# Redistributing products, transposes and normalisation passes over the slots of a self-attention stage

## The chip, the cores and the metric

The kernel runs on one core of one Trainium2 chip. The metric is the device time in microseconds (us): three runs of the kernel before the change gave 3275.17, 3276.03 and 3278.54, so the median is 3276.03. Engines are named as the profile names them: PE is the matrix engine (PEld its weight loads), DVE the vector engine, ACT the scalar engine, POOL the general engine, and SP the queue that issues the transfers. Each engine works through its own list of instructions strictly in the written order, and engines wait for one another through counters (semaphores).

## The reference

The function is one decoder layer on 16 sequences of 224 tokens with 512 channels: self-attention with a rational softmax, cross-attention over 750 context rows, and a feed-forward layer with eight experts, each behind a layer norm and with a residual. The change touches the first part alone. Cut to that part:

```python
def rational_softmax(scores, eps=EPS):
    num = 0.5 * (1.0 + scores * jax.lax.rsqrt(1.0 + scores * scores))
    return num / (jnp.sum(num, axis=-1, keepdims=True) + eps)

def _L0_attn_ref(x, w_qkv, w_out, alibi_slopes):       # 16 heads of 32 channels
    qkv = jnp.transpose((x @ w_qkv.T).reshape(B, T, 3, H, D), (2, 0, 3, 1, 4))
    q, k, v = (qkv[0], qkv[1], qkv[2])
    scores = jnp.einsum('bhtd,bhsd->bhts', q, k) * scale
    scores = scores + alibi                            # -|t - s| * slope of the head
    scores = jnp.where(causal[None, None], NEG, scores)
    probs = rational_softmax(scores, EPS)
    out = jnp.einsum('bhts,bhsd->bhtd', probs, v)
    return jnp.transpose(out, (0, 2, 1, 3)).reshape(B, T, C) @ w_out.T

x = x + _L0_attn_ref(_layernorm(x), ...)
x = x + _L0_xattn_ref(_layernorm(x), ctx_768, mask, W_q, ...)   # its W_q product is made in the first stage too
x = x + _L0_ffn_ref(_layernorm(x), ...)
```

## The kernel before

The kernel has three stages, one after the other: self-attention (with the queries of the cross-attention made along the way), cross-attention with the routing, and the experts. Only the first stage is touched.

**Iterations and slots.** The first stage takes two sequences (448 tokens, held as four pieces of 112 rows) in one iteration, so it has 8 iterations, 0 to 7. Their bodies come in four kinds: "first" (0), "second" (1), "mid" (2 to 6, a loop) and "last" (7). An iteration has 8 slots, one for each pair of a sequence and a group of four heads. Slot s makes the output of the pair s and, ahead of it, the scores and numerators of the pair s+1.

**The chain of a slot.** For the pair s+1: PE `scores` (L807, L811, L815) fill four banks; ACT `roots` squares them (L641), takes the reciprocal root (L643) and squares that (L645); DVE `product_signed` (L486) multiplies scores by root, and `numerator` (L490, L493, L495) finishes the diagonal part, while ACT `off_diagonal` (L649) finishes the rest. For the pair s: PE `values` (L832, L835) sums numerators with V and with ones; ACT `reciprocal` (L653, L655); DVE `output` (L501, L502, L504) divides; ACT `hi_of_output` (L660) and DVE `lo_of_output` (L509) split the result into two halves of precision. ACT runs L660 of a pair at the head of the next slot, before the next L641.

**Units.** Between these steps lie the large products and the transposes, called units and dealt to slots by the table `PLAN` (L221). Each slot has two lists. The first list is evacuated by ACT right after `reciprocal`. Of the second list ACT evacuates the first unit before L649 and the others behind it. `Q0` to `Q3`, `K0` to `K3`, `V0` to `V3` are projections, `OUT0` to `OUT3` the output projection, `Z0` to `Z3` the cross-attention queries of an earlier iteration: 20 products, each of 12 matmuls (three for each of four channel pieces: high by high, high by low, low by high, L737). `T1c0` to `T1c3` transpose the normalised next input `x_in`, and `T2c0` to `T2c3` the normalised residual (L756). In iteration 0 no `OUT2`, `OUT3`, `Z` or `T2` unit is there, and in iteration 1 no `Z` unit. Products alternate between two banks. All transposes share one bank, `tb`: PE may start a transpose only when DVE has read the one before it out of the bank:

```python
if unit[0] == "T":
    n = transpose_number(i, kind, unit)
    ...
        pe.wait_ge(t_free, n)
```

ACT copies the high half of a transpose out of the bank (`hi_of_transpose`, L609), then DVE subtracts it to get the low half and frees the bank (`lo_of_transpose`, L481). DVE does this for a transpose of a slot's first list right behind `output` of that slot, and for one of the second list at the head of the next slot, between `lo_of_output` and `product_signed`.

**Order on PE.** In slot s PE runs the scores of pair s+1, the values of pair s, the units of the first list and those of the second. The values wait for `o_made` of the pair before (L504).

**Layer norms.** `refine` (DVE, L467 to L475) finishes the reciprocal standard deviation: of `x_in` in slot 0 and of the residual `xr` in slot 1, both between L495 and L501. Then ACT's `normalise` (L602) rewrites four pieces of 112 x 512: `x_in` in slot 1 and `xr` (into `xn2`, in tile `work`) in slot 2, both before L649. The counter `xn_made` rises at the fourth piece. SP waits for `xn_made` of the residual before it reloads `xr` (L345), and has the stores of the `Z` products (L335) queued behind that. ACT's copy of `Z2` needs the store of `Z0` to have landed, as both use one buffer. In the last iteration SP loads the first weights of the next stage behind the same wait.

Of the kernel before, what the change touches and what calls it, by code (L numbers as in the profile page):

```python
# [12 lines left out]
TPI = 4  # L13
# [113 lines left out]
def self_attention(nc, ctx, block, handover, x, w_qkvT, w_outT, w_qT, slopes, x1_dram, q2_dram):  # L127
# [14 lines left out]
    x_in = at("rows")("x_in", [R, TPI, C])  # L142
# [30 lines left out]
    xr = sb("xr", [R, TPI, C])  # L173
    work = sb("work", [128, TPI, C])
    xn2 = work[0:R]
# [32 lines left out]
    xn_made = [sem("xn_made0"), sem("xn_made1")]  # L208
# [10 lines left out]


    PLAN = {0: (["Q3", "T2c3"], ["OUT2", "OUT3"]),  # L221
            1: (["K3"], ["V2", "V3", "T1c0"]),
            2: (["Z0", "T1c1"], ["Z1"]),
            3: (["Z2", "T1c2"], []),
            4: (["Z3", "T1c3"], ["OUT0"]),
            5: (["Q0", "T2c0"], ["K0", "OUT1"]),
            6: (["Q1", "T2c1"], ["K1", "V0"]),
# [14 lines left out]
    def units(kind, s, half):  # L242

        return [u for u in (PLAN_LAST if kind == "last" else PLAN)[s][half] if u not in NOT_YET.get(kind, ())]
# [17 lines left out]
    def product_number(i, kind, unit):  # L262
        return number(PRODUCTS, i, kind, unit)
# [13 lines left out]
    def step(i, s):  # L277

        return (i, s) if s < NG else (i + 1, s - NG)

    def has_step(kind, s):
        return s < NG or kind != "last"
# [311 lines left out]
    def _(act):  # L594
        def root_of(half, n):
            act.wait_ge(mv_made[half], n * TPI + TPI)
            act.activation(rstd[half][:], mv[half][:, :, 1], ACT.Abs_reciprocal_sqrt, bias=eps[0:R, 0:1]).then_inc(root_made[half], 1)

        def normalise(half, n, src, dst):
            act.wait_ge(rstd_made[half], n + 1)  # L600
            for j in range(TPI):
                ins = act.activation(dst[:, j, :], src[:, j, :], ACT.Identity, bias=shift[half][:, j:j + 1],  # L602
                                     scale=rstd[half][:, j:j + 1])
            ins.then_inc(xn_made[half], 1)

        def hi_of_transpose(i, kind, unit):
            dst, c = (xT if unit[1] == "1" else x2T), int(unit[3])
            act.wait_ge(t_full, transpose_number(i, kind, unit) + 1)
            act.copy(dst[0][:, c, :], tb[:, 0:TOK]).then_inc(t_hi, 1)  # L609

        def evacuate(i, kind, unit):

            if unit[0] == "T":
                hi_of_transpose(i, kind, unit)
                return
            if unit[:3] == "OUT":
                return
            if unit[0] == "C":
                b = BANK[kind, unit]
                act.wait_ge(gen_full, product_number(i, kind, unit) + 1)  # L620
                act.copy(*handover.key_places(gen[b], int(unit[2]), int(unit[3]))).then_inc(gen_free[b], 1)
                return
            b, g = BANK[kind, unit], int(unit[-1])
            act.wait_ge(gen_full, product_number(i, kind, unit) + 1)
            if unit[0] == "Q":
                act.mul(qT[:, g, :], gen[b][:, 0:TOK], D1 ** -0.5).then_inc(gen_free[b], 1)
            elif unit[0] == "K":
                act.copy(kT[:, g, :], gen[b][:, 0:TOK]).then_inc(gen_free[b], 1)
            elif unit[0] == "V":
                act.copy(v[:, g, :], gen[b][0:R, :]).then_inc(gen_free[b], 1)  # L630
            else:

                act.wait_ge(q2_stored[g % 2], (i - (3 if unit[0] == "Y" else 2)) * 32 + 16 * (g // 2 + 1))
                act.mul(q2[:, g % 2], gen[b][:, 0:TOK], D2 ** -0.5).then_inc(gen_free[b], 1)

        def roots(i, n):
            act.wait_ge(s_full, i * NG + n + 1)

            if not (isinstance(i, int) and i * NG + n == 0):
                act.wait_ge(y_made, i * NG + n)  # L640
            act.activation(u_sb, sc[0:R, :, 0:NPAIR], ACT.Square).then_inc(u_made, 1)  # L641
            act.wait_ge(u_made, i * NG + n + 1)
            act.activation(r_sb, u_sb, ACT.Abs_reciprocal_sqrt, bias=eps[0:R, 1:2]).then_inc(r_made, 1)  # L643
            act.wait_ge(r_made, i * NG + n + 1)
            act.activation(q_sb, r_sb, ACT.Square).then_inc(rr_made, 1)  # L645

        def off_diagonal(i, n):
            act.wait_ge(y_made, i * NG + n + 1)
            act.activation(num[n % 2][:, :, 2 * R:], num[n % 2][:, :, 2 * R:], ACT.Copy, bias=2.0, scale=-1.0).then_inc(off_made, 1)  # L649

        def reciprocal(i, n):
            act.wait_ge(pv_full, i * NG + n + 1)
            act.activation(rden[:], pv[:, T:2 * T], ACT.Abs_reciprocal_sqrt, bias=eps[:, 2:3]).then_inc(rs_made, 1)  # L653
            act.wait_ge(rs_made, i * NG + n + 1)
            act.activation(rden[:], rden[:], ACT.Square).then_inc(rden_made, 1)  # L655

        def hi_of_output(i, n):
            b, g = divmod(n, 4)
            act.wait_ge(o_made, i * NG + n + 1)
            act.copy(oT[0][:, g, b * T:b * T + T], o_sb[:, n % 2, :]).then_inc(o_hi, 1)  # L660
# [3 lines left out]
        for k in range(KC):  # L664
            if k == 2:
                normalise(0, 0, x_in, x_in)
            act.wait_ge(w_loaded[k], 16)
            act.copy(wqkv[0][:, k, :], stage(k)).then_inc(w_hi, 1)
            if k == 2:
                for c in range(KC):  # L670
                    hi_of_transpose(0, "start", f"T1c{c}")
# [12 lines left out]
        for n, (src, dst, k) in enumerate(pieces[4:], 4):  # L684
            act.wait_ge(w_loaded[4 + n % 4], 16 * (n // 4 + 1))
            act.copy(dst[0][:, k, :], work[:, n % 4, :]).then_inc(w_hi, 1)
        evacuate(0, "start", "K2")
        normalise(0, 1, x_in, x_in)

        def body(i, kind):  # L690
            for s in range(NG):
                if s > 0:
                    hi_of_output(i, s - 1)
                elif kind != "first":
                    hi_of_output(i - 1, NG - 1)
                if has_step(kind, s + 1):
                    roots(*step(i, s + 1))
                if s == 0 and kind in ("second", "mid"):
                    root_of(0, i + 1)
                if s == 1 and kind != "first":  # L700
                    root_of(1, i - 1)
                reciprocal(i, s)
                for unit in units(kind, s, 0):
                    evacuate(i, kind, unit)
                late = units(kind, s, 1)
                for unit in late[:1]:
                    evacuate(i, kind, unit)
                if s == 1 and kind in ("second", "mid"):
                    normalise(0, i + 1, x_in, x_in)
                if s == 2 and kind != "first":  # L710
                    normalise(1, i - 1, xr, xn2)
                if has_step(kind, s + 1):
                    off_diagonal(*step(i, s + 1))
                for unit in late[1:]:
                    evacuate(i, kind, unit)
                if kind == "last" and s in (2, 4):
                    for n in range(3):
                        handover.hi_of_piece(act, n + 3 * (s // 4))
                if kind == "last" and s == 3:
                    handover.hi_of_context(act, 0)  # L720

        iterations(act, body)
        hi_of_output(NIT - 1, NG - 1)
        root_of(1, NIT - 1)
# [1103 lines left out]
def decoder_block(nc, x, w_qkvT, w_outT, slopes, w_qT, w_k, w_v, w_o, b_o, ctxT, mask, w_r, w1, w2, bias, out):  # L1828

    scratch = lambda name, shape: nc.dram_tensor(name, shape, F32, kind="Internal").ap()  # L1830
    x1_dram = scratch("x1_dram", [B * T, C])
    q2_dram = scratch("q2_dram", [B, 128, KC, T])
    xn_dram = scratch("xn_dram", [B * T + CAP, C])
    table_dram = scratch("table_dram", [E * CAP, 2])
    with ExitStack() as ctx:
        handover = Handover(nc, ctx, ctxT, mask, q2_dram, w_k, w_v, w_o)
        with nc.Block() as block:
            self_attention(nc, ctx, block, handover, x, w_qkvT, w_outT, w_qT, slopes, x1_dram, q2_dram)
            cross_attention(nc, ctx, block, handover, mask, x1_dram, b_o, w_r, bias, out, xn_dram, table_dram)
    experts(nc, w1, w2, xn_dram, table_dram, out)  # L1840
# [42 lines left out]
```

## Time and profile before

| | us |
|---|---|
| median of three runs | 3276.03 |
| the profiled execution, its own time | 3286.76 |
| its span, first to last instruction | 3284.9 |
| PE busy over the span | 3043.6 (93%) |
| DVE busy | 1644.6 (50%) |
| ACT busy | 1347.1 (41%) |
| POOL busy | 733.1 (22%) |

The first stage takes about the first 770 us. Iteration 4, from one `product_signed` to that of eight slots later, runs from 395.70 to 480.04 us of the span, and iterations 3 and 5 have the same length within 0.05 us. Within one kernel the engines' busy shares differ strongly by stage: in the expert layer PE alone is full, in the first stage DVE and ACT are busy for most of the time too. So the change has to be read from the first stage's own rows, and there by the start times of one line from slot to slot.

### The profile page before, as it was taken

The numbers are of one execution on the slowest core, as the hardware profiler recorded it, in microseconds if no ns is written. First come the engines' busy times: TensorE is split into PE (matmuls) and PEld (weight loads), VectorE is DVE, ScalarE is ACT, GpSimd is POOL, SyncE is SP. The second block draws the span as 40 slices with busy tenths as digits, with TensorE's granted clock in tenths as the row PEclk, the third lists the DMA queues.
The fourth block names the chain that finished last, engine by engine and source line by source line (L and its number), as shares of the span: only waits on it lengthen the run. The fifth ranks groups of instructions, "written<-read, shape, count | busy, mean of one in ns | idle before, by whom it ended". The sixth has DMA issues, their size and how long they took to land. (4 is left out here: it accounts for less than half of the span.)

```text
span 3284.9 us, 50660 instructions
## 1 busy us (share of the span) xinstructions
PE 3043.6 (93%) x19312; PEld 2491.3 (76%) x19312; DVE 1644.6 (50%) x3785; ACT 1347.1 (41%) x2298; POOL 733.1 (22%) x560
## 2 busy tenths in 40 slices
PE   6889999878999999999999959999999999999997
PEld 4667777756777777777777738888888888888886
DVE  5888888863555556555555633323233323333321
ACT  5677777764555555555555521111111111121111
POOL 0000000011112122221212124242524242424232
PEclk9889999989999999999999969999999999999999
DMA  2011111124111111111111013141414141414132
GB/s 98 23 35 46 44 37 42 45 80 132 39 38 38 44 37 51 54 37 37 38 43 37 17 48 102 52 97 52 97 52 104 51 102 52 97 52 97 52 74 36
DMA packets 93874, 189.70 MB, mean 58 GB/s; under 512 B 17568, under 2 KB 27552, under 8 KB 91712
## 3 DMA queue, kind: packets, MB, share of 16 engines
q1 hardware_dynamic: 79168, 158.68, 15.9%
q0 software_dynamic: 14592, 29.43, 5.0%
q8 instruction: 81, 1.33, 0.2%
q14 instruction: 33, 0.27, 0.0%
HBM read 140.25 MB, written 47.82 MB: 57 GB/s over the span
## 5 line engine op out<-in xcount | busy, mean ns | idle before, releaser
L1757 ACT ACTIVATE f_hf<-f_h 128x448 f32<-128x448 f32 x256 | 139.8, 546 | 1012.4 <-PE f_h L1784 979.7
L1728 DVE CAST f_hh<-f_hf 128x448 fp32r<-128x448 f32 x256 | 106.4, 416 | 845.3 <-ACT f_hf L1757 824.5
L1799 PE MATMUL f_y<-f_w2h,f_hh 128*128 128x512 f32 x896 | 357.4, 399 | 0.0
L1687 POOL TENSOR_TENSOR f_w1l<-f_raw,f_w1h 128x512 fp32r<-128x512 f32 x128 | 182.4, 1425 | 777.3 <-DVE f_w1h L1711 777.1
L1799 PE MATMUL f_y<-f_w2h,f_hl 128*128 128x512 f32 x896 | 354.0, 395 | 0.0
L1799 PE MATMUL f_y<-f_w2l,f_hh 128*128 128x512 f32 x896 | 352.2, 393 | 0.0
L1380 ACT ACTIVATE c_s_sb<-c_s_sb,c_nmx 112x750 f32<-112x750 f32 x256 | 236.1, 922 | 200.4 <-DVE c_nmx L1214 198.5
L1372 ACT COPY c_pT<-psum 125x672 f32<-125x672 f32 x256 | 184.8, 722 | 244.8 <-PE psum L1475 236.8
L1475 PEld LDWEIGHTS psum<-a_ident,c_s_sb 112*125 112x125 f32 x1536 | 199.2, 195 | 93.7 <-issue 88.8
L1784 PE MATMUL f_h<-f_xTh,f_w1h 128*128 128x448 f32 x1024 | 254.8, 370 | 2.9 <-DVE f_xTl L1716 1.4
L1784 PE MATMUL f_h<-f_xTl,f_w1h 128*128 128x448 f32 x1024 | 250.0, 366 | 0.0
L1784 PE MATMUL f_h<-f_xTh,f_w1l 128*128 128x448 f32 x1024 | 249.3, 365 | 0.0
L1475 PE MATMUL psum<-a_ident,c_s_sb 112*125 112x112 f32 x1536 | 229.2, 287 | 11.9 <-ACT c_pT L1372 11.9
L1210 DVE CUSTOM_DVE_ANT_0 c_s_sb<-psum,c_mb 112x750 f32<-112x750 f32 x256 | 238.3, 931 | 0.0
L1466 PE MATMUL psum<-h_kT,h_q 64*112 64x376 f32 x1024 | 207.9, 526 | 23.6 <-DVE c_mx L1210 22.4
L1784 PEld LDWEIGHTS f_h<-f_xTh,f_w1h 128*128 128x128 f32 x1024 | 188.1, 188 | 50.9 <-DVE f_xTl L1716 23.4
L1784 PEld LDWEIGHTS f_h<-f_xTh,f_w1l 128*128 128x128 f32 x1024 | 192.4, 188 | 16.7
L1784 PEld LDWEIGHTS f_h<-f_xTl,f_w1h 128*128 128x128 f32 x1024 | 192.2, 188 | 16.5
L1799 PEld LDWEIGHTS f_y<-f_w2h,f_hl 128*128 128x128 f32 x896 | 168.2, 188 | 39.6
L1799 PEld LDWEIGHTS f_y<-f_w2l,f_hh 128*128 128x128 f32 x896 | 168.9, 189 | 29.7
L1799 PEld LDWEIGHTS f_y<-f_w2h,f_hh 128*128 128x128 f32 x896 | 168.3, 188 | 29.4
L1198 DVE RECIPROCAL c_rec<-c_den 112x1 f32<-112x1 f32 x256 | 41.7, 163 | 262.1 <-PE psum L1466 116.5
(246 smaller groups left out, 5833.5 us busy)
## 6 DMA issues: line engine op xcount, KB each, us to landing
f_raw<-in_w SPq DMA_DIRECT2D x128, 512.0 KB, 4.2
h_craw<-in_ctxT SPq DMA_DIRECT2D x16, 1125.0 KB, 5.1
a_x_in<-in_x SPq DMA_DIRECT2D x9, 896.0 KB, 5.7
a_xr<-in_x SPq DMA_DIRECT2D x8, 896.0 KB, 6.0
x_dram<-a_xr SPq DMA_DIRECT2D x8, 896.0 KB, 4.8
q_dram<-a_q SPq DMA_DIRECT2D x32, 224.0 KB, 5.6
h_q<-q_dram SPq DMA_DIRECT2D x16, 448.0 KB, 5.4
c_x<-x_dram SPq DMA_DIRECT2D x16, 448.0 KB, 4.9
```

Of the source, the lines that this page charges most:

```text
L1198: dve.reciprocal(rec[:, h:h + 1], den[:, h:h + 1]).then_inc(rec_made, 1)
L1210: nc.vector.tensor_tensor_reduce(out=half(s_sb[:, h % 4, :]), in0=score_view(h), in1=half(mb[:]), scale=1.0, scalar=-FLT_MAX, op0=ALU.add, ...
L1372: act.copy(probs_view(h), pt_view).then_inc(p_copied, 1)
L1380: act.activation(s_sb[:, h % 4, :], s_sb[:, h % 4, :], ACT.Exp, bias=nmx[:, h:h + 1], accum_out=den[:, h:h + 1]).then_inc(e_made, 1)
L1466: mm = pe.matmul(scb[e][0:R, a, 0:HW], q[rows, m, t0:t0 + R], kT[rows, m, j0:j0 + HW], start=True, stop=True, tile_position=(64 * e, 0))
L1475: mm = pe.transpose(ptb[0:JB, 128 * j:128 * j + R], s_sb[:, h % 4, JB * j:JB * j + JB], ident[:])
L1687: pool.tensor_tensor(w1s[1][:, l % NSLOT].rearrange("p k c -> p (k c)"), raw1[:, g % 2, l % 2, :], w1s[0][:, l % NSLOT].rearrange("p k c - ...
L1728: dve.tensor_copy(hs[0][:, l % 2, c * HC:c * HC + HC], hf[:, c, :]).then_inc(h_hi, 1)
L1757: act.activation(hf[:, c, :], H[:, 0:HC], ACT.Gelu_apprx_tanh).then_inc(free, 1)
L1784: mm = pe.matmul(H[:, 0:HC], w1s[a][:, l % NSLOT, k, :], xT[l // FB % 2][b][:, k, c * HC:c * HC + HC], start=q + k == 0, stop=(q, k) == (2 ...
L1799: mm = pe.matmul(Y[t][:], hs[a][:, l % 2, 128 * t:128 * t + 128], w2s[b][:, l % NSLOT, :], start=j == 0 and q == 0, stop=last_of_expert(l) ...
```

## The change

Two things are moved, and no instruction is added or taken away. In the table, `V3` and `T1c0` go from slot 1 to slot 2, `Z1` and `T1c1` go from slot 2 to slot 3, where `T1c2` now is in the second list. The order among the products and among the transposes stays as it is. On ACT, the pass that normalises `x_in` goes from slot 1 (before L649) to the end of slot 0. The pass that normalises `xr` goes from slot 2 (before L649) in two halves to the ends of slots 1 and 2. The last iteration keeps its own table but has the split pass.

```diff
     PLAN = {0: (["Q3", "T2c3"], ["OUT2", "OUT3"]),
-            1: (["K3"], ["V2", "V3", "T1c0"]),
-            2: (["Z0", "T1c1"], ["Z1"]),
-            3: (["Z2", "T1c2"], []),
+            1: (["K3"], ["V2"]),
+            2: (["V3"], ["Z0", "T1c0"]),
+            3: (["Z1", "T1c1"], ["Z2", "T1c2"]),
             4: (["Z3", "T1c3"], ["OUT0"]),
...
-        def normalise(half, n, src, dst):
+        def normalise(half, n, src, dst, *js):
             act.wait_ge(rstd_made[half], n + 1)
-            for j in range(TPI):
+            for j in js or range(TPI):
                 ins = act.activation(dst[:, j, :], src[:, j, :], ACT.Identity, bias=shift[half][:, j:j + 1],
                                      scale=rstd[half][:, j:j + 1])
-            ins.then_inc(xn_made[half], 1)
+            if j == TPI - 1:
+                ins.then_inc(xn_made[half], 1)
...
-                if s == 1 and kind in ("second", "mid"):
-                    normalise(0, i + 1, x_in, x_in)
-                if s == 2 and kind != "first":
-                    normalise(1, i - 1, xr, xn2)
                 if has_step(kind, s + 1):
                     off_diagonal(*step(i, s + 1))
                 for unit in late[1:]:
                     evacuate(i, kind, unit)
+                if s == 0 and kind in ("second", "mid"):
+                    normalise(0, i + 1, x_in, x_in)
+                if s in (1, 2) and kind != "first":
+                    normalise(1, i - 1, xr, xn2, 2 * s - 2, 2 * s - 1)
```

From `normalise` on, line numbers of the changed kernel are higher by one.

What PE has in a row in slot 3 of a middle iteration, from the values of pair 3 to the scores of pair 5, before (`a_x2T` by `a_wq2` is a `Z` product, `a_ident,a_x_in` a `T1` transpose):

```order
L835 MATMUL psum<-a_ew,a_ones 32x112 x4
L761 REGISTER_ALU
L737 MATMUL psum<-a_x2Th,a_wq2h 128x448 x4
L737 MATMUL psum<-a_x2Tl,a_wq2h 128x448 x4
L737 MATMUL psum<-a_x2Th,a_wq2l 128x448 x4
L756 MATMUL psum<-a_ident,a_x_in 128x112 x4
L804 REGISTER_ALU
L807 MATMUL psum<-a_qT,a_kT 112x112 x4
```

The same stretch of PE in the changed kernel:

```order
L836 MATMUL psum<-a_ew,a_ones 32x112 x4
L738 MATMUL psum<-a_x2Th,a_wq2h 128x448 x4
L738 MATMUL psum<-a_x2Tl,a_wq2h 128x448 x4
L738 MATMUL psum<-a_x2Th,a_wq2l 128x448 x4
L757 MATMUL psum<-a_ident,a_x_in 128x112 x4
L762 REGISTER_ALU
L738 MATMUL psum<-a_x2Th,a_wq2h 128x448 x4
L738 MATMUL psum<-a_x2Tl,a_wq2h 128x448 x4
L738 MATMUL psum<-a_x2Th,a_wq2l 128x448 x4
L757 MATMUL psum<-a_ident,a_x_in 128x112 x4
L805 REGISTER_ALU
L808 MATMUL psum<-a_qT,a_kT 112x112 x4
```

Slot 3 now holds two transposes, and the second stands directly before the scores of the next slot.

What DVE has at the end of slot 3 and the head of slot 4 of a middle iteration, before (L504 ends `output`, L481 is the low half of a transpose, L509 the low half of the output):

```order
L504 SCALAR_TENSOR_TENSOR a_o_sb<-a_dt 128x224
L481 TENSOR_TENSOR a_xTl<-psum,a_xTh 128x448
L509 TENSOR_TENSOR a_oTl<-a_o_sb,a_oTh 128x224
L485 REGISTER_ALU
L486 TENSOR_TENSOR a_ew<-psum,a_ew 112x1344
```

The same stretch of DVE in the changed kernel:

```order
L504 SCALAR_TENSOR_TENSOR a_o_sb<-a_dt 128x224
L481 TENSOR_TENSOR a_xTl<-psum,a_xTh 128x448
L509 TENSOR_TENSOR a_oTl<-a_o_sb,a_oTh 128x224
L481 TENSOR_TENSOR a_xTl<-psum,a_xTh 128x448
L485 REGISTER_ALU
L486 TENSOR_TENSOR a_ew<-psum,a_ew 112x1344
```

The first L481 is of `T1c1` and still stands behind L504; the second, of `T1c2`, is new at this place.

What ACT has at the turn from slot 0 to slot 1 of a middle iteration, before:

```order
L609 CAST a_x2Th<-psum 128x448
L649 ACTIVATE a_ew<-a_ew 112x4x112
L660 CAST a_oTh<-a_o_sb 128x224
L637 REGISTER_ALU
L641 ACTIVATE a_ew<-psum 112x1344
```

The same stretch of ACT in the changed kernel (L602 is `normalise`):

```order
L610 CAST a_x2Th<-psum 128x448
L650 ACTIVATE a_ew<-a_ew 112x4x112
L600 REGISTER_ALU
L602 ACTIVATE a_x_in<-a_x_in,a_shift_106,a_rstd_102 112x512 x4
L661 CAST a_oTh<-a_o_sb 128x224
L638 REGISTER_ALU
L642 ACTIVATE a_ew<-psum 112x1344
```

The four normalisations now stand between the off-diagonal numerators and the copy of the output of pair 0.

## Rows read from the trace of the kernel before

**Rows 1.** Timeline, DVE, L486 in slots 0 to 3: start, length, engine, line, idle.

```profile
395.70 1.56 DVE L486 TENSOR_TENSOR a_ew<-psum,a_ew 112x1344 f32<-112x1344 f32 x1 [0.78 <-ACT a_ew L643]
...
407.27 1.55 DVE L486 TENSOR_TENSOR a_ew<-psum,a_ew 112x1344 f32<-112x1344 f32 x1
...
418.18 1.56 DVE L486 TENSOR_TENSOR a_ew<-psum,a_ew 112x1344 f32<-112x1344 f32 x1 [1.79 <-ACT a_ew L643]
...
428.90 1.56 DVE L486 TENSOR_TENSOR a_ew<-psum,a_ew 112x1344 f32<-112x1344 f32 x1 [2.24 <-ACT a_ew L643]
...
438.82 1.56 DVE L486 TENSOR_TENSOR a_ew<-psum,a_ew 112x1344 f32<-112x1344 f32 x1 [2.25 <-ACT a_ew L643]
```

**Rows 2.** Busy time by engine in stretches; last columns PEclk, DMA share, GB/s.

```profile
395.70:480.04 84.34, 77.30 (x689) 60.91 (x689) 69.89 (x102) 62.07 (x90) 0.00 (x0) 0.96 0.16 44
426.15:429.56 3.41, 3.41 (x35) 2.59 (x35) 1.05 (x2) 3.35 (x4) 0.00 (x0) 0.50 0.75 180
432.98:435.88 2.90, 0.00 (x0) 0.03 (x1) 2.83 (x6) 1.11 (x4) 0.00 (x0) 1.00 0.24 79
```

**Rows 3.** Timeline, DVE, end of the chain in slot 3.

```profile
433.62 1.09 DVE L495 SCALAR_TENSOR_TENSOR a_ew<-a_ew,a_keep 112x896 f32<-112x896 f32 x1
...
435.35 0.39 DVE L504 SCALAR_TENSOR_TENSOR a_o_sb<-a_dt 128x224 f32<-128x224 f32 x1
435.65 0.62 DVE L481 TENSOR_TENSOR a_xTl<-psum,a_xTh 128x448 fp32r<-128x448 f32 x1
```

**Rows 4.** Timeline, DVE, slot 0, last step of refine.

```profile
402.22 0.16 DVE L475 SCALAR_TENSOR_TENSOR a_shift<-a_mv,a_rstd 112x4 f32<-112x4 f32 x1
```

**Rows 5.** Timeline, ACT, slots 0 to 4.

```profile
403.46 0.38 ACT L660 CAST a_oTh<-a_o_sb 128x224 fp32r<-128x224 f32 x1 [2.46 <-DVE a_o_sb L504]
403.75 1.29 ACT L641 ACTIVATE a_ew<-psum 112x1344 f32<-112x1344 f32 x1
...
410.86 2.93 ACT L602 ACTIVATE a_x_in<-a_x_in,a_shift,a_rstd 112x512 f32<-112x512 f32 x4
413.69 0.56 ACT L649 ACTIVATE a_ew<-a_ew 112x448 f32<-112x448 f32 x1
414.16 0.56 ACT L630 COPY a_v<-psum 112x512 f32<-112x512 f32 x1
...
432.44 0.55 ACT L634 ACTIVATE a_q<-psum 128x448 f32<-128x448 f32 x1 [1.46 <-DMA q_dram<-a_q]
...
436.06 1.28 ACT L641 ACTIVATE a_ew<-psum 112x1344 f32<-112x1344 f32 x1
```

**Rows 6.** Timeline, PE, slots 2 and 3.

```profile
426.06 0.95 PE L832 MATMUL psum<-a_ew,a_v 112*32 112x224 f32 x8 [3.04 <-ACT a_ew L649]
...
428.44 1.58 PE L737 MATMUL psum<-a_x2Th,a_wq2h 128*128 128x448 f32 x4
...
431.51 0.55 PE L756 MATMUL psum<-a_ident,a_x_in 112*128 112x112 f32 x4
431.99 0.46 PE L807 MATMUL psum<-a_qT,a_kT 32*112 32x112 f32 x8
```

**Rows 7.** Timeline, PE, slots 2 and 3 of iteration 1, after idle time.

```profile
175.96 0.73 PE L807 MATMUL psum<-a_qT,a_kT 32*112 32x112 f32 x8 [1.14 <-DVE a_ew L486]
...
177.22 0.50 PE L815 MATMUL psum<-a_alibi_q,a_alibi_k 32*112 32x336 bf16 x4
...
183.73 1.01 PE L756 MATMUL psum<-a_ident,a_x_in 112*128 112x112 f32 x4
184.42 2.03 PE L737 MATMUL psum<-a_wouth,a_oTh 128*112 128x512 f32 x4
```

**Rows 8.** Timeline, SP's queue, slot 2.

```profile
426.44 1.02 SPq L335 DMA_DIRECT2D q_dram<-a_q  x2
```

**Rows 9.** Timeline, ACT, slot 1 of iteration 0.

```profile
75.78 0.58 ACT L649 ACTIVATE a_ew<-a_ew 112x448 f32<-112x448 f32 x1
...
79.38 1.29 ACT L641 ACTIVATE a_ew<-psum 112x1344 f32<-112x1344 f32 x1
```

## The prediction

> **What bounds the kernel now.** The table of busy shares comes first. PE at 93% of the span says little here, since the change is confined to the first stage; one iteration of it lasts 84.34 us, in which PE is busy for 77.30, DVE for 69.89 and ACT for 62.07 [rows 2]. No engine is full, so the iteration is set by a chain that goes from engine to engine. The next view is the start of L486 from slot to slot, in iteration 4 [rows 1]: slots 0 to 3 last 11.57, 10.91, 10.72 and 9.92 us. The third view, the timeline of one slot, gives the floor of 9.92. L486 starts at 428.90, L495 4.72 later, L504 6.45 later [rows 3], L641 of the next slot 0.71 behind that [rows 5], and the next L486 2.76 behind L641. The sum is 9.92. The chain is: DVE's three passes and L495, `output`, ACT's copy of the output, ACT's square and root. PE's products are off this chain as long as scores and values are ready. In slot 3 PE even sits idle for 2.90 us between scores and values [rows 2].
>
> So two questions decide for each moved instruction. Does it stand on ACT between L504 and L641? And does it stand on PE ahead of the scores that L641 reads? What can be won in slots 0 to 3 is little. The same chain with `refine` in it (0.88 us: its five steps end at 402.38 [rows 4], and L504 comes 6.45 + 0.88 = 7.33 behind L486 of slot 0) needs 10.80. Slot 1 is 0.11 over that, and slot 2 is 0.80 over 9.92.
>
> **The pass over `x_in` at the end of slot 0.** Four normalisations hold ACT for 2.83 us, 410.86 to 413.69 [rows 5]. They wait for `refine`, which ends at 402.22 + 0.16 = 402.38 [rows 4], and L660 of pair 0 stands behind them. They run from 402.41 to 405.24. L660 starts at 405.24 where it started at 403.46, and L641 0.29 later (403.46 to 403.75) at 405.53. L486 follows at 405.53 + 2.76 = 408.29. It was at 407.27, held there not by ACT but by DVE's own residual work, which covers 0.76 of the delay. **Cost 1.02.** The cover of ACT's idle time does not help: ACT was idle for 2.46 us before L660 [rows 5], but 1.4 of it lies before `refine` is done.
>
> **Slot 1.** With slot 0's shift L486 is at 408.29, L504 at 415.62, and L660 on time would be at 416.04 (L504 + 0.42, since L641 is 0.71 and L660 0.29 ahead of it). The first half of the pass over `xr` waits for the second `refine`, which ends at 408.29 + 6.68 = 414.97, and takes 1.41, half of 2.83. It ends at 416.41. L641 is at 416.70, L486 at 419.46, so the slot lasts 11.17 against 10.91. **Cost 0.26.** The late L649 of before (6.42 behind L486 instead of 4.72 [rows 1, 3, 5]) goes, but almost nothing hung on it.
>
> **Slot 2.** PE has done its one product of slot 1 and waits for L504 for about 4 us. The values then start at 416.15. After 3.04 us of idle time they took 2.38 us to the next product, and that product with its two successors 3.07 up to L756 [rows 6], in a stretch with a granted clock of 0.50, which is 1.2 GHz [rows 2]. By the same two numbers `V3` starts at 418.53. It is 512 wide: I take 3.3 us, 3.07 enlarged by 0.25. `Z0` runs from 421.85 to 424.40, with 2.55 as `Z` at full clock. ACT copies `Z0` before L649, which thus starts at 424.94 instead of 419.46 + 4.72 = 424.18. L649 holds ACT for 0.47 (413.69 to 414.16 [rows 5]); I take the same for the high half of `T1c0`, and then come two normalisations: 424.94 + 0.47 + 0.47 + 1.41 = 427.29 for L660, where 426.33 would be on time, 0.96 late. The slot lasts 10.88 against 10.72. **Cost 0.16** at the low clock. At the full clock `Z0` ends before 424.18, L649 is on time and L660 at 426.53, 0.20 late: 10.12, a gain of 0.60. I take the low clock, as the wait is longer than the 3.04 that went before it.
>
> **Slot 3: two transposes and one bank.** Here is the largest term. `T1c2` may start only when DVE has subtracted `T1c1` out of the bank, and that subtraction (L481) still follows L504 by 0.30 and takes 0.62 [rows 3]. PE has finished `Z2` long before (values at about 426.4, two products and `T1c1` until 433.1) and then waits until L504 at 436.79, plus 0.96 (0.30 + 0.62 and 0.04 for the hand-over). The scores of pair 5, which L641 needs 0.71 behind L504, are queued behind that transpose. At half clock the transpose holds PE for 0.69 (183.73 to 184.42), and the scores take 175.96 to 177.72, so 1.76 [rows 7]. L641 is 0.96 + 0.69 + 1.76 + 0.02 = 3.43 behind L504 instead of 0.71. **Cost 2.72.** At full clock the transpose holds PE for 0.48 (431.51 to 431.99 [rows 6]) and the scores end at 432.98, where PE falls idle [rows 2], so 0.99: L641 is 2.43 behind, and the cost is 1.72. The idle time ahead is 4.6 us. I take the half clock, the nearest case in the rows; 1.72 and 2.72 are the bounds.
>
> The Trainium skill, "TensorE: Matmul & The Clock Gate", part 1, holds that throttled is the engine's resting state and that only activity lifts it; the section on oscillation describes kernels in which each wait makes the following work start cold. By that rule the balanced table speaks against itself, since it gathers the idle time in front of the critical scores; by the rule slot 3 costs 2.72, without it 1.72. The trace agrees so far: half clock stands in the rows right after a wait of 3.04.
>
> **Transfers.** The reload of `xr` and the `Z` stores move with the end of the pass over `xr`, now at 427.4 instead of some 2 us earlier. The store of `Z0` goes out at 428.3 instead of 426.44 [rows 8]. It landed 6.0 later, as ACT's copy of `Z2` at 432.44 waited for it [rows 5]. Now that copy is possible at 434.3. L649 is due at 430.34 + 4.72 = 435.1, so it costs nothing; without this cover it would still be in front of a transpose that comes at 437.7.
>
> **Iterations and sum.** A middle iteration: 1.02 + 0.26 + 0.16 + 2.72 = 4.16. Slots 4 to 7 and their table are unchanged and begin with PE as far along as before, so 0. Iteration 1 has no `Z` units, but the same pass in slot 0 and the same pair of transposes; I take it as a sixth: 6 x 4.16 = 25.0. Iteration 0 gains in slot 1: there `V3` and `T1c0` held ACT until L641 at 79.38, and now L641 can follow L649 (75.78) by 0.47 + 0.29, at 76.54: -2.84 [rows 9]. Its slot 3 costs 2.72 in the same way, so -0.1 together. Iteration 7 has only the halved pass: between 0.26, as in slot 1 above, and 1.41, a whole pair late; I take 0.6. The sum is 25.0 - 0.1 + 0.6 = 25.5 us. The profiled execution took 3286.76 and would take 3312.3; it was 10.7 above the median, so for the median 3276.03 + 25.5 = 3301.5, 0.8% slower.
>
> **The rivals.**
> *Full clock throughout.* PE recovers before the scores. Middle iteration: 1.02 + 0.26 - 0.60 + 1.72 = 2.40; six of them 14.4, iteration 0 -2.84 + 1.72 = -1.1, iteration 7 0.6: +13.9, 3289.9. For it: the wait of 2.90 in slot 3 was followed by values that were only partly slow. Against it: the new waits are longer.
> *The low clock lasts into slot 4.* `Z3`, `T1c3` and `OUT0` then end later than the next scores are due, by about 1 us in each of six: +31, 3307.
> *The pass in slot 0 is hidden.* Should `refine` come earlier than I read it, 1.02 falls away six times: +19, 3295. Against it: the rows of DVE fix its place behind L495.
> *The other side: balance wins.* The mechanism is slot 3. If `T1c1`'s subtraction reached DVE while `Z2` runs (before 433.1), `T1c2` would lie in the idle time of PE, and if the normalisations lay in ACT's idle time, slots 1 and 2 would fall to 10.80 and 9.92: -0.91 in each of six and -2.84 in iteration 0, -8.3, 3267.7. It decides on whether L481 can come before L504. In the trace it stands behind it, and DVE's list in the changed kernel keeps it there.
>
> **How the numbers follow.** Chances: my forecast 0.60, full clock 0.17, low clock into slot 4 0.10, slot 0 hidden 0.07, balance wins 0.03, no sizable effect 0.03. The range leaves out the last two and the far end of the full-clock case: 3289 to 3308. A change of 0.2%, 6.6 us, is about what a measurement of this kernel can tell from none. Slower by more is 0.93, within it 0.04, faster 0.03.
>
> **What would show it.** In the changed profile: slot 3 near 12.6 us from L486 to L486, an L756 pair in which the second starts about 1 us behind L504 with some 4.6 us of idle PE before it; slot 0 near 12.6 with L602 directly before L660; slots 4 to 7 unchanged; slot 1 of iteration 0 shorter by 2.8. The prediction is wrong if slot 3 stays at 9.92, or if PE's scores stand ready before L660 there.

## The result and the profile after

The kernel became slower. Four runs of the changed kernel gave a median of 3307.64 us (3306.43 to 3312.16), beside 3275.60 for four of the kernel before; the ratio is 1.0113 with a 95% interval of 1.0095 to 1.0131, that is 31 to 43 us on 3276. The forecast was 3301.5, or +25.5 us. The direction is as forecast and so is the place of the largest loss, slot 3; the size is not: carried over by the ratio, 3276.03 becomes 3313.0, which lies above the range of 3289 to 3308. The medians themselves differ by 32.0 only, which would give 3308.1, the upper end of the range, so how far the forecast missed is less certain than that it came out low.

The head of the page after:

```profile
span 3306.1 us, 50660 instructions
PE 3049.2 (92%) x19312; PEld 2498.8 (76%) x19312; DVE 1650.4 (50%) x3785; ACT 1348.6 (41%) x2298; POOL 732.5 (22%) x560
```

The instructions are the same in number, and the busy time of every engine over the span is within 6 us of what it was. Most of what was lost is waiting; in the first stage PE is also busy for 9.3 us longer (649.56 and 658.83 below), at a slightly lower granted clock. Where it lies is shown by the busy time in the stages (columns as in [rows 2]; the last but two is the granted clock). The first row is the first stage, up to the first scores of the cross-attention, the second row the second stage. Kernel before:

```profile
0.00:771.68 771.68, 649.56 (x5576) 511.21 (x5577) 584.31 (x865) 518.76 (x752) 18.72 (x45) 0.92 0.17 52
771.68:1980.81 1209.13, 1110.03 (x7781) 883.08 (x7781) 674.10 (x2107) 621.50 (x1186) 244.27 (x158) 0.95 0.16 47
```

Changed kernel:

```profile
0.00:802.86 802.86, 658.83 (x5577) 515.47 (x5577) 585.84 (x865) 520.01 (x752) 18.70 (x45) 0.91 0.17 50
802.86:2002.06 1199.20, 1106.47 (x7780) 885.02 (x7781) 674.40 (x2107) 622.30 (x1186) 243.99 (x158) 0.95 0.16 47
```

The first stage is 31.2 us longer. The second stage, whose code is the same, is 9.9 us shorter, so the two spans differ by 21.2 only. The runs e5 and e6 below show that this second number belongs to the one profiled execution of the kernel before.

Inside the first stage the start of L486 answers to [rows 1]. Iteration 4 of the changed kernel, slots 0 to 3:

```profile
412.77 1.56 DVE L486 TENSOR_TENSOR a_ew<-psum,a_ew 112x1344 f32<-112x1344 f32 x1 [0.78 <-ACT a_ew L644]
425.35 1.56 DVE L486 TENSOR_TENSOR a_ew<-psum,a_ew 112x1344 f32<-112x1344 f32 x1 [0.93 <-ACT a_ew L644]
436.51 1.56 DVE L486 TENSOR_TENSOR a_ew<-psum,a_ew 112x1344 f32<-112x1344 f32 x1 [2.24 <-ACT a_ew L644]
447.69 1.56 DVE L486 TENSOR_TENSOR a_ew<-psum,a_ew 112x1344 f32<-112x1344 f32 x1 [1.73 <-ACT a_ew L644]
460.63 1.56 DVE L486 TENSOR_TENSOR a_ew<-psum,a_ew 112x1344 f32<-112x1344 f32 x1 [2.69 <-ACT a_ew L644]
```

| slot of iteration 4, us | before | forecast | after |
|---|---|---|---|
| 0 | 11.57 | 12.59 | 12.58 |
| 1 | 10.91 | 11.17 | 11.16 |
| 2 | 10.72 | 10.88 | 11.18 |
| 3 | 9.92 | 12.64 | 12.94 |

Slot 3 holds the largest loss. DVE there, at the end of `output` and behind it:

```profile
454.14 0.39 DVE L504 SCALAR_TENSOR_TENSOR a_o_sb<-a_dt 128x224 f32<-128x224 f32 x1
454.44 0.62 DVE L481 TENSOR_TENSOR a_xTl<-psum,a_xTh 128x448 fp32r<-128x448 f32 x1
```

PE in the same slot, in the changed kernel (start, length, operation, idle time in brackets):

```profile
449.32 0.98 PE L738 MATMUL psum<-a_x2Th,a_wq2l 128*128 128x448 f32 x4
455.12 1.01 PE L757 MATMUL psum<-a_ident,a_x_in 112*128 112x112 f32 x4 [4.81 <-DVE a_xTl L481]
456.06 0.73 PE L808 MATMUL psum<-a_qT,a_kT 32*112 32x112 f32 x8
...
457.31 0.50 PE L816 MATMUL psum<-a_alibi_q,a_alibi_k 32*112 32x336 bf16 x4
```

and ACT over the same time:

```profile
456.16 0.53 ACT L610 CAST a_xTh<-psum 128x448 fp32r<-128x448 f32 x1 [3.18 <-PE psum L757]
456.59 0.38 ACT L661 CAST a_oTh<-a_o_sb 128x224 fp32r<-128x224 f32 x1
457.86 1.29 ACT L642 ACTIVATE a_ew<-psum 112x1344 f32<-112x1344 f32 x1 [0.88 <-PE psum L816]
```

PE has finished `Z2` and waits 4.81 us for L481, the subtraction that frees the bank. The scores are queued behind, and ACT's square (L642), ready after L661, waits another 0.88 for them. The granted clock of this stretch:

```profile
455.12:460.14 5.02, 5.02 (x56) 3.09 (x56) 0.93 (x2) 3.06 (x4) 0.00 (x0) 0.50 0.00 0
```

### The profile page after: what moved, and what is told of

It is laid out like the page before. It is cut to its first block and busy times, and to the rows that moved or that the text cites. A ratio compares the mean times of both kernels' runs of the same rounds, so it can differ in the third digit from the quotient of the medians.

```text
span 3306.1 us, 50660 instructions
## 1 busy us (share of the span) xinstructions
PE 3049.2 (92%) x19312; PEld 2498.8 (76%) x19312; DVE 1650.4 (50%) x3785; ACT 1348.6 (41%) x2298; POOL 732.5 (22%) x560
## 5 line engine op out<-in xcount | busy, mean ns | idle before, releaser
L1691 POOL TENSOR_TENSOR f_w2l<-f_raw,f_w2h 128x512 fp32r<-128x512 f32 x128 | 169.2, 1322 | 0.0
```

Of the source, the lines that this page charges most:

```text
L1691: pool.tensor_tensor(w2s[1][:, l % NSLOT], raw2[:, g % 2, l % 2, :], w2s[0][:, l % NSLOT].bitcast(F32), ALU.subtract).then_inc(w_lo, 1)
```

## The experiments

The stage lengths below are read from each kernel's trace up to the first scores of the cross-attention. For the kernel before it is 771.7, for the changed one 802.9. Of the time behind the last L486 of the stage two sizes occur, 48.1 to 48.4 and 49.7 to 50.0 us. Both occur with the changed kernel (e5 below), so some 1.5 us of a difference between two stages can come from there.

### e1 and e2: each part alone

e1 is the kernel before with only the three table rows of the change. e2 is the changed kernel with the old table:

```diff
-            1: (["K3"], ["V2"]),
-            2: (["V3"], ["Z0", "T1c0"]),
-            3: (["Z1", "T1c1"], ["Z2", "T1c2"]),
+            1: (["K3"], ["V2", "V3", "T1c0"]),
+            2: (["Z0", "T1c1"], ["Z1"]),
+            3: (["Z2", "T1c2"], []),
```

> The new table alone, with the normalisation passes where they were before. My theory (queues in written order): slot 3 of each of iterations 0 to 6 lasts 12.94 us as in the changed kernel (+3.02), since the second transpose still waits for the first one's bank; slot 0 stays 11.58, slot 1 falls to 10.80, but slot 2 rises to about 13, because the whole pass over xr now stands behind a copy of Z0 that comes late and ahead of L649. A middle iteration is about 5 us longer than before, and the first stage 30 to 35 us longer, so no better than both parts together. Rival (the normalisations are what costs): the stage is no more than 10 us longer.

> The moved normalisation passes alone, with the table as before. My theory: slot 0 +1.0, slot 1 +0.26, slot 2 -0.8 (the pass no longer stands ahead of L649), slot 3 unchanged at 9.92: a middle iteration +0.5 us, the first stage 3 to 5 us longer. Rival (the normalisations are what costs): the stage is over 15 us longer.

e1: stage 800.3 (+28.6, somewhat under the 30 to 35 expected), ratio 1.0078 (1.0061 to 1.0095). Slots 0 to 3 of iteration 4 are 11.58, 10.78, 12.71 and 12.94. In two of the seven iterations slot 3 is 11.9 instead of 12.94. ACT in slot 2, where the pass over `xr` stands behind the late copy of `Z0` and ahead of L649:

```profile
440.88 0.54 ACT L634 ACTIVATE a_q<-psum 128x448 f32<-128x448 f32 x1 [1.97 <-PE psum L737]
441.32 2.92 ACT L602 ACTIVATE a_work<-a_xr,a_shift,a_rstd 112x512 f32<-112x512 f32 x4
444.14 0.56 ACT L649 ACTIVATE a_ew<-a_ew 112x448 f32<-112x448 f32 x1
```

e2: stage 777.4 (+5.8, above the 3 to 5 expected), ratio 1.0025 (1.0013 to 1.0038). Slots 0 to 3 are 12.59, 11.19, 9.93 and 9.92. The four slots come out as expected, a net 0.5 for a middle iteration. What I had not expected is slot 5 of iteration 1 at 11.93 instead of 10.36, slot 4 of iterations 3 and 5 at 10.50 and 10.65 instead of 9.92, and iteration 1, whose slots 0 and 1 together lose 1.2. Slot 5 of iteration 2 (11.98) and slot 4 of iteration 6 (10.51) are long too, but they were so before (11.97 and 10.67).

So the table costs most of it. The two parts do not add up (28.6 + 5.8 = 34.4, together 31.2). One reason is slot 2, where the halved pass repairs part of what the table does: 12.71 becomes 11.18. Another is slot 5, which is 12.94 and 13.16 in iterations 0 and 1 of e1 and 11.44 and 11.95 in the first execution of the changed kernel; this part differs between executions of one program (e5).

### e3: free the bank earlier

```diff
             dve.scalar_tensor_tensor(num[n % 2], u_sb, 3.0, num[n % 2], ALU.subtract, ALU.mult).then_inc(y_made, 1)
+            if between:                      # slot 3: (i, kind, "T1c1"), no longer behind output()
+                lo_of_transpose(*between)
             dve.wait_ge(y_made, i * NG + n + 1)
```

> The changed kernel, with DVE subtracting T1c1 out of the bank between L493 and L495 of slot 3 instead of behind L504 (0.62 us on the chain, but about 2.7 us earlier). My theory (the wait of T1c2 for the bank is the cost of slot 3): slot 3 falls from 12.94 to 10.5 to 10.9, and the first stage is 14 to 17 us shorter than in the changed kernel. Rival (slot 3 is long because two products and two transposes are too much for PE): slot 3 stays near 12.9 or grows by 0.6.

The stage is 785.9, 16.9 us shorter than in the changed kernel; ratio to before 1.0059 (1.0042 to 1.0076). Slot 3 is 10.79 or 10.32 to 10.33, not the 9.92 of before. DVE:

```profile
441.44 0.62 DVE L481 TENSOR_TENSOR a_xTl<-psum,a_xTh 128x448 fp32r<-128x448 f32 x1
441.98 1.08 DVE L497 SCALAR_TENSOR_TENSOR a_ew<-a_ew,a_keep 112x896 f32<-112x896 f32 x1
...
443.69 0.39 DVE L506 SCALAR_TENSOR_TENSOR a_o_sb<-a_dt 128x224 f32<-128x224 f32 x1
```

and PE in the same slot:

```profile
442.12 1.00 PE L759 MATMUL psum<-a_ident,a_x_in 112*128 112x112 f32 x4 [3.12 <-DVE a_xTl L481]
```

PE has the same products and transposes as in the changed kernel. Only the place of one 0.62 us subtraction differs: it now lies 2.25 ahead of the output's last step (L506 here) instead of 0.30 behind it. So the load of two products and two transposes is not what makes slot 3 long. The wait for the one bank is, and freeing it earlier takes back most of the 3.02.

### e4 and e7: keep PE at full clock

Matmuls on constant weights are put in PE's waits; their result is overwritten. e4 has the first place, e7 all three:

```diff
+                    if unit == "T1c2":       # slot 3; e7 also ahead of values(i, 2): 13, ahead of values(i, 5): 9
+                        nxt = "Z3" if kind == "mid" else "OUT0"
+                        pe.wait_ge(gen_free[BANK[kind, nxt]], uses_before(i, kind, nxt))
+                        for _ in range(16):
+                            pe.matmul(gen[BANK[kind, nxt]][:, 0:TOK], wqkv[0][:, 0, 0:128], wqkv[0][:, 0, 0:TOK], start=True, stop=True)
                     run(i, kind, unit)
```

> The changed kernel, with 16 matmuls of 448 columns on constant weights, whose result is overwritten, put on PE between Z2 and T1c2 in slot 3 of iterations 0 to 6, so that PE is busy in most of its wait. My theory (1.0 to 1.3 us of the 3.02 in slot 3 is the half clock of the transpose and the scores): slot 3 falls to 11.6 to 11.7, the stage is 8 to 9 us shorter than in the changed kernel. Rival (the clock plays no part, the order alone costs): slot 3 stays at 12.9.

> The changed kernel with constant matmuls (their result is overwritten) in three waits of PE in iterations 0 to 6: 13 before the values of slot 2, 16 between Z2 and T1c2 in slot 3, 9 before the values of slot 5. My theory (the rest of what I missed is the half clock after waits): slot 2 of the middle iterations falls from 10.95-12.0 to 10.1-10.3, slot 3 is 11.8, slot 5 of iterations 0 and 1 falls from 11.4-11.95 to 10.0-10.5; the first stage is 13 to 18 us shorter than in the changed kernel. Rival (slots 2 and 5 are long from the order of ACT alone): they stay where they were.

e4: stage 797.2, 5.7 shorter than in the changed kernel; ratio 1.0085 (1.0069 to 1.0102). PE in slot 3 of iteration 4:

```profile
447.15 3.56 PE L876 MATMUL psum<-a_wqkvh 128*128 128x448 f32 x16 [0.45 <-ACT a_q L635]
452.01 0.60 PE L757 MATMUL psum<-a_ident,a_x_in 112*128 112x112 f32 x4 [1.29 <-DVE a_xTl L481]
452.54 0.46 PE L808 MATMUL psum<-a_qT,a_kT 32*112 32x112 f32 x8
```

Slot 3 is 11.76 in the middle iterations and about 12.05 in the first two. The transpose takes 0.60 instead of 1.01, its distance to the scores is 0.53 instead of 0.94: 1.18 of the 3.02 is the half clock, 1.84 is the order alone. The stage gained less than the 8 to 9 I had written, though the seven slots 3 together gave 7.6: slot 2 of the middle iterations rose at the same time, from 10.95 to 12.01 in the changed kernel to 11.73 to 12.00 (2.8 together), and slot 5 of iteration 0 from 11.44 to 12.96.

e7: stage 786.8, 16.1 shorter; ratio 1.0051 (1.0035 to 1.0067). Slot 2 of the middle iterations is 10.07 or 10.08 and no slot 5 is above 10.51. Slot 3 is 11.77 in two of the middle iterations and 12.65 to 12.67 in three. In iteration 4, one of the three, `Z1` ran from 434.75 to 438.85 with 0.58 of the clock granted, so the added matmuls began late and ended at 445.09, 1.2 us after L481 had freed the bank. PE in slot 2 of iteration 4, values at full clock and `V3` behind them:

```profile
423.16 0.58 PE L833 MATMUL psum<-a_ew,a_v 112*32 112x224 f32 x8 [1.11 <-DVE a_o_sb L504]
...
424.44 1.18 PE L738 MATMUL psum<-a_wqkvh,a_xTh 128*112 128x512 f32 x4
```

The rival of a full clock throughout had been priced at +13.9; with PE kept busy the stage is +15.1. That the two lie so close is in part luck: three slots 3 are 0.9 longer than the order alone makes them, and slot 5 of iteration 2, which was 11.97 before the change, is 10.51.

### e5 and e6: both kernels once more

> The changed kernel, unchanged, timed again beside the kernel before. The profiled executions of the two differ by 21.3 us in their spans, of which the first stage holds +31.2, while the second stage is 9.9 us shorter, though its code is the same. My theory: the difference of the second stage is how one execution happens to run, the first stage's is not. Then the first stage is again at 801 to 805 us, and the median is 31 to 38 us above that of the kernel before. Rival (a longer first stage really shortens the second): the median is only 20 to 26 us above.

> The kernel before, profiled once more. My theory: its first stage is again at 771 to 773 us, and its second stage is not at 1209 but nearer to the 1188 to 1200 that the other kernels' traces show, with fewer stretches at the half clock. Rival: it is again at about 1209, so that the second stage is really longer in this kernel than in the others.

e5: the changed kernel's stage is 803.0, its median 3306.88 beside 3272.82, ratio 1.0099 (1.0082 to 1.0115). e6, the kernel before:

```profile
0.00:771.12 771.12, 648.98 (x5576) 511.08 (x5577) 584.57 (x865) 518.64 (x752) 18.71 (x45) 0.92 0.17 52
771.12:1964.36 1193.24, 1098.70 (x7780) 878.99 (x7780) 675.98 (x2107) 621.80 (x1186) 243.77 (x158) 0.96 0.16 47
```

The first stage repeats within 0.6 us in either kernel. Its parts do not: in e5 slot 5 of iterations 0 and 1 is 12.85 and 12.96, where the first execution of the changed kernel had 11.44 and 11.95, and the time behind the last L486 is 48.2 instead of 49.7. The clock over slot 5 of iteration 0, from the values on, in the first execution and in e5:

```profile
109.66:116.50 6.84, 6.84 (x52) 5.63 (x53) 5.77 (x7) 5.47 (x7) 0.00 (x0) 0.77 0.00 0
109.01:115.90 6.89, 6.89 (x45) 5.52 (x46) 5.82 (x7) 4.92 (x6) 0.00 (x0) 0.55 0.00 0
```

The second stage varies from 1193 to 1209 with one and the same program, and from 1188 to 1199 over the other kernels. It runs longest where most time was granted at half clock: the stretches at 1.2 GHz in it sum to 116 us at 1209.1, to 96 at 1193.2 and to 89 at 1188.3. In e5 the second stage of the changed kernel is 1194.7, within 1.5 of e6. So the 9.9 us is no effect of the change. The medians differ by 32.0 and 34.1, in keeping with the stage.

### e8: what can be won in these slots

From the kernel before, without moving a transpose:

```diff
-            2: (["Z0", "T1c1"], ["Z1"]),
-            3: (["Z2", "T1c2"], []),
+            2: (["Z0", "T1c1"], []),
+            3: (["Z1", "T1c2"], ["Z2"]),
...
+                output(i, s)
                 if s == 1 and kind != "first":
                     refine(1, i - 1)
-                output(i, s)
...
+                if s == 1 and kind in ("second", "mid"):
+                    normalise(0, i + 1, x_in, x_in, 2, 3)      # behind K3's copy
                 late = units(kind, s, 1)
+                early = 0 if kind == "mid" and s == 3 else 1   # Z2's copy behind L649
...
+                if s == 0 and kind in ("second", "mid"):
+                    normalise(0, i + 1, x_in, x_in, 0, 1)      # end of slot 0
```

The whole pass over `xr` stays in slot 2, ahead of L649.

> From the kernel before, not the changed one: Z1 moved from slot 2 to slot 3 and no transpose moved; Z2's copy in slot 3 behind L649; the first half of the pass over x_in at the end of slot 0, the second in slot 1 behind K3's copy; the second refine behind output instead of before it. My theory: slot 1 falls from 10.90 to about 10.1, slot 2 from 10.72 to 9.92, the others stay: 1.6 us in each of six iterations, the first stage 7 to 10 us shorter than before, less what the half clock takes in slot 5 (1.5 us wherever it falls). Rival (slots 1 and 2 are held by PE's three products, and the freed time is taken by a late score): the stage is within 3 us of before or longer.

Stage 761.2, 10.5 shorter than before, where 7 to 10 were expected; 8.9 of it lie ahead of the last L486. Median 3265.58, ratio 0.9974 (0.9963 to 0.9984). Slots 1 and 2 of the middle iterations are 9.95 to 9.99 and 9.92. The half pass at the end of slot 0 costs nothing in the middle iterations. The several parts of the edit were not tried one by one. ACT in iteration 3:

```profile
313.87 1.52 ACT L602 ACTIVATE a_x_in<-a_x_in,a_shift,a_rstd 112x512 f32<-112x512 f32 x2 [1.42 <-DVE a_shift L475]
315.29 0.37 ACT L661 CAST a_oTh<-a_o_sb 128x224 fp32r<-128x224 f32 x1
...
320.50 0.52 ACT L629 COPY a_kT<-psum 128x448 f32<-128x448 f32 x1
320.92 1.52 ACT L602 ACTIVATE a_x_in<-a_x_in,a_shift,a_rstd 112x512 f32<-112x512 f32 x2
```

It moves the output's copy by 0.37 only, from 314.92 to 315.29, which DVE's residual work of 0.76 covers. Slot 0 stays 11.58.

### e9 and e10: the loads of iteration 7, and PE's clock

In iteration 7 the first stage has one more wait, found in passing. ACT of the kernel before, slot 2:

```profile
685.33 1.28 ACT L89 CAST h_wkh<-h_stage 128x512 fp32r<-128x512 f32 x2 [7.11 <-DMA h_stage<-in_w_k]
```

e9 is e8 with SP's loads put ahead of the wait for the pass over `xr`; e10 adds matmuls as in e4 in two places (12 before the values of slot 1 in iteration 0, 8 before those of slot 5):

```diff
                 store_x1(i - 1)
+                if kind == "last":
+                    sp.wait_ge(x_loaded, (NIT + 1) * 16)
+                    sp.wait_ge(mv_made[0], (NIT + 1) * TPI)
+                    for n in range(4):
+                        handover.load_piece(sp, n)

                 wait_apart(xn_made[1], i)
```

> The version of e8 with SP's four loads of the next stage's first weights, in iteration 7, put ahead of the wait for the pass over xr instead of behind it. My theory (ACT stands 7.5 us in slot 2 of iteration 7 for the first of these loads, with the output copy queued behind): slot 2 of iteration 7 falls from about 19.8 to 10.5 to 12, the first stage is another 8 to 9 us shorter than in e8, and the kernel some 15 us shorter than before. Rival (something later in the stage, the context load or the W_q products of the end, takes the time up again): the stage is less than 4 us shorter than in e8.

> The version of e9 with constant matmuls (their result is overwritten) in two waits of PE: 12 before the values of slot 1 in iteration 0, 8 before the values of slot 5 in iterations 0 to 6. My theory (half clock after a wait is what is left in these slots): slot 1 of iteration 0 falls from 12.7 to 10.3 to 11.5, no slot 5 is at 11.94 any more but all are at 10.4 to 10.5: the first stage is 3 to 5 us shorter than in e9. Rival (added matmuls delay the values as much as the clock did): no gain, or a longer stage.

e9: slot 2 of iteration 7 falls from 19.80 to 11.88 as expected, but slot 3 rises from 11.19 to 12.25, for ACT now meets another transfer:

```profile
681.79 1.17 ACT L636 ACTIVATE a_q<-psum 128x448 f32<-128x448 f32 x2 [3.44 <-DMA q_dram<-a_q]
```

Iteration 7 is 6.9 shorter, the stage only 2.3 (758.9), a miss against the 8 to 9 expected. The rival, that something later takes the time up, had been put at under 4: the stage lies there, and slot 3's 1.06 is of that kind. The rest is spread over the start (+0.5), iterations 0 to 6 (+2.1 in iteration 0, +0.1 net in the others) and the time behind the last L486 (+1.9). Two kernels' single executions are compared there, and the time behind the last L486 varies as much with one program (49.7 and 48.2), so I do not put it down to the edit. The ratio, over five runs, is 0.9951 (0.9937 to 0.9965).

e10: stage 749.8, every slot 5 at 10.06 to 10.44, slot 1 of iteration 0 at 11.55 instead of 13.22. The median is 3252.62, ratio 0.9936 (0.9923 to 0.9950). The stage is 9.1 shorter than in e9, where 3 to 5 were expected: 6.3 come from the slots named, and 3.2 from the start (the first L486 is at 43.74 instead of 45.19, ahead of all added matmuls) and from the time behind the last L486 (48.2 instead of 50.0), which I do not put down to the edit; other slots take 0.4 back. It is the fastest version here, and it beats both kernels.

## Why the prediction was right and wrong

**Right: the chain and the questions asked of it.** Slot 0 was worked out as 12.59 and is 12.58; slot 1 as 11.17 and is 11.16. The normalisations stand directly before L661, as forecast:

```profile
419.48 2.93 ACT L602 ACTIVATE a_x_in<-a_x_in,a_shift,a_rstd 112x512 f32<-112x512 f32 x4 [1.41 <-DVE a_shift L475]
422.32 0.36 ACT L661 CAST a_oTh<-a_o_sb 128x224 fp32r<-128x224 f32 x1
```

**Right: the mechanism of slot 3, including the bank, the order on DVE and the half clock.** e3 removes the first and e4 the last, and in the middle iterations slot 3 came within 0.2 us of what was expected of each. Behind the 4.81 us of idle time the transpose, the scores and the values were granted 0.50. The Trainium skill, in "TensorE: Matmul & The Clock Gate" (part 1 and the section on oscillation), describes throttled as the resting state and kernels in which the work behind each wait starts cold. The trace agrees here, but not behind every wait: values that had waited 1.44 us in slot 5 of iteration 2 ran at the full clock.

**Wrong: the size, 25.5 against 31.2 in the stage.** These terms were mis-sized (the figures are those of the first execution of the changed kernel):

- *The distance from the transpose to the scores at half clock.* I took 0.69 from 183.73 and 184.42 of [rows 7], where a large product follows. With scores behind it it is 0.94 (455.12 to 456.06). The loss is 3.02 instead of 2.72 in each of seven iterations: 2.1 us.
- *Slot 2.* I took 10.88, with `V3` at 3.3 us. It is 12.01, 11.50, 11.18, 10.95 and 10.96 in iterations 2 to 6, on average 0.44 more, together 2.2 us. In iteration 4 `V3` takes 3.56 (435.60 to 439.16). ACT's copy of `Z0` then starts at 441.89, and L650 at 442.33, where 4.72 behind L486 (436.51) would be 441.23. How much of a product falls into the stretch at half clock differs from iteration to iteration; with that clock gone (e7) the slot is 10.07 every time, close to the 10.12 given for full clock.
- *"Slots 4 to 7 and their table are unchanged and begin with PE as far along as before, so 0".* This step failed. Slot 5 is 11.44 and 11.95 in iterations 0 and 1 instead of 9.95 and 10.36, +3.1 together, while in iteration 2 it falls from 11.97 to 10.40 and slot 4 of iteration 6 from 10.67 to 9.92, -2.3 together. PE does not begin them as far along as before. The values of slot 5 in iteration 0, in the kernel before and in the changed one:

```profile
108.97 0.59 PE L832 MATMUL psum<-a_ew,a_v 112*32 112x224 f32 x8 [1.47 <-DVE a_o_sb L504]
109.66 0.97 PE L833 MATMUL psum<-a_ew,a_v 112*32 112x224 f32 x8 [3.00 <-DVE a_o_sb L504]
```

  In the kernel before, `OUT0` of slot 4 ran mostly at half clock and filled part of that wait (PE was granted 0.50 from 100.00 to 105.29); in the changed kernel it ran at the full clock, so PE was done earlier, waited longer and ran slowly behind the wait. PE in slot 5 of iteration 1 of the changed kernel:

```profile
197.65 0.58 PE L833 MATMUL psum<-a_ew,a_v 112*32 112x224 f32 x8 [2.65 <-DVE a_o_sb L504]
...
199.58 1.86 PE L738 MATMUL psum<-a_xTh,a_wqkvh 128*128 128x448 f32 x4
...
208.74 0.46 PE L808 MATMUL psum<-a_qT,a_kT 32*112 32x112 f32 x8
```

and ACT, waiting for these scores:

```profile
209.76 1.29 ACT L642 ACTIVATE a_ew<-psum 112x1344 f32<-112x1344 f32 x1 [1.92 <-PE psum L816]
```

  After a wait of 2.65 the values and `Q0` run slowly, and with three products in the slot PE does not make it up before the scores. The kernel before has the same thing in its iteration 2 and the changed kernel in its iterations 0 and 1. This shift belongs to the edit, for it is the same in the second execution of each: the waits ahead of the values of slot 5 in iterations 0, 1 and 2 are 1.49, 1.66 and 1.83 in e6 and 3.17, 3.45 and 1.22 in e5. What it costs is less firm. In the first execution the edit moved the loss more than it made one (0.8 net); in e5 slots 4 and 5 cost 3.2 net. e7 keeps PE busy there, and it is gone. I had priced a low clock that lasts into slot 4 as a rival, but not a new one in slot 5.
- *Iteration 7.* I took 0.6. Slot 1 is 11.62 instead of 10.79 and slot 2 19.77 instead of 19.47: 1.1.
- *The start* of the stage was 0.4 later, and iteration 0 won 2.7 in slot 1 instead of 2.84.

2.1 + 2.2 + 3.1 - 2.3 + 0.5 + 0.4 + 0.1 = 6.1, against the 5.7 that were missing; iteration 1, counted as a middle one, gives 0.2 of it back (its slots 0, 1 and 2 changed by +1.57, -0.35 and 0.00, not by +1.02, +0.26 and +0.16). So the account closes for this pair of executions. In e5 slot 3 has the same 2.1, but slot 2 has 2.8 and slots 4 and 5 have 3.2, and 1.5 less behind the last L486 makes up for most of that.

**Wrong: the range.** It reached to 3308 and so left 6.5 us above the forecast. The bounds had been set for slots 0 to 3 and one rival for slot 4. Nothing had been set aside for the half clock in slots of the same stage that the change leaves alone, though [rows 1, 2] came from an iteration that happens not to show it, and iteration 2 does. What remains between 31.2 in the stage and the 32.0 and 34.1 between the medians lies within the runs' own spread, 3269 to 3281 for the kernel before in e5.

## What to carry to other kernels

Before two transposes, or any two users of one PSUM bank, are dealt to one slot, find the instruction that frees the bank and the place it has in its engine's queue: what mattered here is not how full PE is but what stands behind the second user, here the scores of the next slot. Work fills an engine's idle time only if its input is ready at the start of that time; four normalisations in the 2.46 us before the output's copy cost 1.0, and two of them nothing. Where PE waits ahead of a slot full of products, allow for the half clock there, or keep PE busy: constant matmuls in three waits took 16 us off the changed kernel's stage (e7), but where they ended too late they became the wait.

## What the runs showed of the hardware

- After 4.81 us of idle time PE was granted 0.50 of its clock (1.2 GHz) over the 5.02 us of the transpose, the scores and the values. Shorter waits were followed by the half clock too. In slot 5 of iteration 2 of the kernel before the wait was 1.88 us, and over the 3.84 us from the start of the values PE was granted 0.56 of its clock; in slot 5 of iteration 1 of the changed kernel the wait was 2.65. Behind 1.47 and 1.61 us in iterations 0 and 1 of the kernel before the clock stayed full. With constant matmuls ending 1.29 us before the transpose (e4), transpose and scores ran at full clock.
- The same four 112x112 transposes took 0.55 to 0.60 us at 2.4 GHz and 1.00 to 1.01 at 1.2 GHz, the scores 0.99 and 1.76, values 1.35 and 2.47. The distance to the next instruction depends on which it is: 0.69 to a product, 0.94 to the scores.
- The second stage of one and the same program (the kernel before) took 1193 and 1209 us in two executions, with 96 and 116 us of it at half clock. That alone is 0.5% of the kernel, so a difference of the first stage is better read from the stage than from the span.
